# A graph layer's aggregation: edges packed 128 to a slot across rows

## The chip, the core and the metric

One NeuronCore of a Trainium2 chip runs the kernel. The metric is the device time in microseconds, from a few timed executions. One execution was also profiled; its trace covers a span that is a little shorter than its device time.

## What is computed

A graph layer on N = 1354 nodes with D = 128 features. The adjacency matrix is sparse (about 5 entries in a row; the first rows have many more, up to 77), and its entries differ from row to row. Each entry a[i, j] contributes gelu(s[i] + d[j] + b), weighted with a[i, j].

```python
s = x @ msg_w[:, :D].T
d = x @ msg_w[:, D:].T
messages = gelu(s[:, None, :] + d[None, :, :] + msg_b)          # exact gelu
aggregated = einsum('ijd,ij->id', messages, adj)                # only where adj != 0
new = concatenate([x, aggregated]) @ upd_w.T + upd_b
h = gelu(new) + x
out = layernorm(x + layernorm(h) * ln_w + ln_b)
```

## The kernel before

The rows are cut into 11 tiles of 128. x is transposed on TensorE and multiplied with the weights: d_rows goes to a table in DRAM (line 268), s_rows stays in SBUF, dT is the transposed d (line 845).

For each tile DVE finds the eight largest entries of every row and their columns (MAX8, line 540, and FIND_INDEX8, line 547). Tile 0, whose rows are full, is cut into four interleaved segments and tile 1 into two, so there are 15 segments, 115 slots in all. A slot holds one entry of each of the tile's 128 rows. GpSimd (POOL) gathers the table row of each slot's entry with an indirect DMA, one per slot (line 317). DVE adds s (line 585), ACT applies Gelu (line 386), DVE makes a diagonal matrix of the weights (line 728), and TensorE adds the product of both into the tile's sum in PSUM (line 930). Every row's diagonal entry is one of its slots.

A row with more entries than its slots hold is left over. ACT counts each tile's entries with Abs and Sign (lines 372 and 377, two tiles in lines 353 and 349), DVE compares (line 613) and lists the rows in chunks of 32. One indirect DMA on POOL loads their adjacency rows (line 326). For each pair of rows, TensorE spreads the row over 128 partitions (line 903), ACT computes Gelu over all 1354 columns (line 408), and DVE multiplies and sums in thirds (line 700).

The end runs in four groups of tiles: ACT copies the sums (line 418), TensorE multiplies them with the update weights (line 939), ACT applies Gelu (line 424), DVE centres (lines 761 to 765) and normalises twice (lines 773 to 779, with a square root on ACT, line 431), and each group is stored. The groups' additions, centring and norms alternate on DVE, so that a group can be finished before the next one's gathers have landed.

Each engine runs its own program in order, written out by hand; semaphores tie them together. What stands behind a waiting instruction on the same engine waits too.

Of the kernel before, what the change touches and what calls it, by code (L numbers as in the profile page):

```python
# [15 lines left out]
P = 128  # L34
BANK = 512
SLOTS = 8
# [3 lines left out]
def layer(nc, x, adj, msg_w, msg_b, upd_w, upd_b, ln_w, ln_b, out):  # L40
# [5 lines left out]
    SEGS_OF_TILE = [4, 2] + [1] * (TILES - 2)  # L46
    TILE_OF_SEG = [t for t in range(TILES) for _ in range(SEGS_OF_TILE[t])]
    SEGS = len(TILE_OF_SEG)
    FIRST_SEG = [TILE_OF_SEG.index(t) for t in range(TILES)]
    SPLIT_TILES = 2  # L50
    NC = -(-N // 4) * 4
    BANKS = -(-NP // BANK)
    TPB = BANK // P
    THIRDS = [(0, -(-N // 3)), (-(-N // 3), 2 * -(-N // 3)), (2 * -(-N // 3), N)]
    STREAMS = 3
    CHUNK = 32
    MAX_CHUNKS = -(-N // CHUNK)

    SLOTS_OF_SEG = [7 if t == 1 or t >= TILES - 3 else SLOTS for t in TILE_OF_SEG]
    FIRST_SLOT = [sum(SLOTS_OF_SEG[:seg]) for seg in range(SEGS + 1)]  # L60


    CUT = {SEGS_OF_TILE[0]: 5, SEGS - 1: 5}
    PIECES = [(seg, lo, hi) for seg in range(SEGS)
              for lo, hi in (((0, CUT[seg]), (CUT[seg], SLOTS_OF_SEG[seg])) if seg in CUT else ((0, SLOTS_OF_SEG[seg]),))]
    SEG_END = [max(p for p in range(len(PIECES)) if PIECES[p][0] == seg) + 1 for seg in range(SEGS)]

    LANDED = [16 * sum(b - a for _, a, b in PIECES[p % STREAMS:p + 1:STREAMS]) for p in range(len(PIECES))]
    assert FIRST_SLOT[SEGS] * P <= TILES * NC
    HEAVY_AT = SEG_END[SEGS_OF_TILE[0]] - 1  # L70
    EARLY_DIAGS = 3
    EARLY = 2

    GROUPS = [(0, 4), (4, 7), (7, 9), (9, 10), (10, 11)]
    NORMS = [(0, 4), (4, 7), (7, 9), (9, 11)]

    CENTRED = [sum(hi <= b for _, hi in GROUPS) for _, b in NORMS]
    MOMENTS = [n for k, m in enumerate(CENTRED) for n in (m + k, m + k + 1)]
    assert max(b - a for a, b in GROUPS) <= TPB

    GROUP_END = [SEG_END[FIRST_SEG[b - 1] + SEGS_OF_TILE[b - 1] - 1] for _, b in GROUPS]

    with ExitStack() as ctx:  # L86
# [6 lines left out]
        def sem(name):  # L93
            return ctx.enter_context(nc.semaphore(name))


# [5 lines left out]
        msgb_bc = sb("msgb_bc", [P, D], F32)  # L102
# [6 lines left out]
        adj_sb = sb("adj_sb", [P, TILES, NC], F32)  # L109
# [3 lines left out]
        identb = sb("identb", [P, P], BF16)  # L113
# [4 lines left out]
        sel = sb("sel", [P, CHUNK], BF16)  # L118
        zerob = sb("zerob", [1, BANK], BF16)

        top_w = sb("top_w", [P, SEGS, SLOTS], F32)
        top_j = sb("top_j", [P, SEGS * SLOTS], U32)
        g = sb("g", [P, FIRST_SLOT[SEGS], D], F32)

        diag = adj_sb[:, :, :].rearrange("p t n -> p (t n)")[:, 0:FIRST_SLOT[SEGS] * P].rearrange(
            "p (k q) -> p k q", q=P)

        nnz = sb("nnz", [P, TILES], F32)
        held = sb("held", [P, SEGS, SLOTS], F32)
        n_held = sb("n_held", [P, TILES], F32)  # L130
        heavy = sb("heavy", [P, TILES], F16)
        light = sb("light", [P, TILES], F32)
# [9 lines left out]
        counts = sb("counts", [1, 2], I32)  # L142

        pick = sb("pick", [P, TILES, CHUNK], F32)
        picked = sb("picked", [P, TILES, CHUNK], F32)
        id_sum = sb("id_sum", [P, CHUNK], F32)
        id_rep = sb("id_rep", [P, P // CHUNK, CHUNK], F32)
        spread = sb("spread", [P, NP], BF16)
        row_id = sb("row_id", [P, 1], F32)
        row_ix = sb("row_ix", [P, 1], I32)  # L150
        arow = sb("arow", [P, N], F32)
        part = sb("part", [P, N], BF16)
        sTh = sb("sTh", [P, CHUNK], F32)
        msg = sb("msg", [P, 2, N], F32)
        sum3 = sb("sum3", [P, 3, CHUNK], F32)
        aggh = sb("aggh", [P, P // CHUNK, CHUNK], F32)
        agghT = sb("agghT", [P, D], F32)
        agg_part = sb("agg_part", [P, D], BF16)

        aggS = sb("aggS", [P, NP], F32)  # L160
        h = d_rows
        xb = sb("xb", [P, TILES, D], F32)
        y = sb("y", [P, TILES, D], F32)
# [12 lines left out]

        def new_bank(k):

            return work((k + 3) % 4)
# [5 lines left out]
        adj_pad = sem("adj_pad")  # L185
        consts = sem("consts")
# [7 lines left out]
        adj_head = [sem(f"adj_head{t}") for t in range(SPLIT_TILES)]  # L194
        adj_in = [sem(f"adj_in{u}") for u in range(STREAMS)]
# [5 lines left out]
        sel_half = sem("sel_half")  # L201
        starts_ready = sem("starts_ready")
        top_done = sem("top_done")
        found = sem("found")
        idx_ready = sem("idx_ready")
        cleared = sem("cleared")
        abs_done = sem("abs_done")
        nnz_ready = sem("nnz_ready")
        list_step = sem("list_step")
# [18 lines left out]
        aggh_ready = sem("aggh_ready")
# [24 lines left out]
        def _(sp):  # L253
# [25 lines left out]
            for u in range(STREAMS):  # L279
# [3 lines left out]
                if rows < P:  # L283
                    sp.wait_ge(adj_pad, 2)
# [691 lines left out]
```

## Time and profile before

| what | us |
|---|---|
| median of 3 runs | 191.58 |
| lowest and highest | 190.92, 192.81 |
| the profiled execution | 190.92 |
| its span in the trace | 189.1 |
| busy: DVE, POOL, PE, ACT | 142.3, 125.4, 103.0, 92.7 |

The page's busy line gives each engine's share of the span. The chain that ended last is followed back from the last instruction, at each step to what released it. In the timeline and the groups, L317 is line 317, "x" counts instructions, PE is TensorE, and a bracket names what an engine waited for. One fp32 matmul is recorded as two instructions; PEclk is the granted clock as a share of 2.4 GHz.

### The profile page before, as it was taken

How to read it: one execution, taken by the hardware profiler on the slowest of the kernel's cores; microseconds unless marked ns; L12 is line 12 of the kernel's file. 1: busy time of each engine (PE TensorE's matmuls, PEld its weight loads, DVE VectorE, ACT ScalarE, POOL GpSimd, SP SyncE). 2: the span in 40 equal slices, each digit the busy share in tenths (PEclk: the TensorE clock that was granted, in tenths of full speed). 3: DMA queues.
4: the chain of work that ended last, by engine and by line, in shares of the span. 5: the costliest groups of instructions: out<-in, count | busy, mean ns of one | idle time of the engine just before them, and what ended most of it. 6: DMA issues, size and time to landing. Idle time of an engine off the chain costs nothing.

```text
span 189.1 us, 1938 instructions
## 1 busy us (share of the span) xinstructions
PE 103.0 (54%) x436; PEld 70.7 (37%) x436; DVE 142.3 (75%) x351; ACT 92.7 (49%) x105; POOL 125.4 (66%) x123
## 2 busy tenths in 40 slices
PE   0897460000019920698998749339869570917620
PEld 0794130000019920111111129329857370816610
DVE  6699999999989238799999979996049504865442
ACT  2259999958400413688787600038214322655240
POOL 3004777777878878877777788888777778777000
PEclk9999855555555585555555555966999967585555
DMA  5959999221011151111211121111122312232100
GB/s 143 325 168 339 369 382 304 103 93 56 28 56 47 42 182 36 42 56 56 55 50 48 56 57 31 28 42 29 54 56 57 103 51 56 49 89 57 42 0 22
DMA packets 10350, 18.23 MB, mean 96 GB/s; under 512 B 2263, under 2 KB 7020, under 8 KB 10342
## 3 DMA queue, kind: packets, MB, share of 16 engines
q0 software_dynamic: 3824, 8.24, 16.2%
q1 hardware_dynamic: 6154, 9.67, 14.6%
q10 hardware_dynamic: 364, 0.23, 0.5%
q8 instruction: 3, 0.05, 0.1%
q14 instruction: 5, 0.04, 0.1%
HBM read 16.72 MB, written 1.41 MB: 96 GB/s over the span
## 4 chain that ended last, share of the span: by engine, by line
POOL 59%; issue 19%; PE 7%; DMA 7%; ACT 3%; DVE 3%; POOLq 1%; SPq 0%; DVEq 0%
POOL g L317 58%; PE aggp L930 4%; DMA xt<-in_x_dram 3%; DMA g<-d_table,top_j 3%; PE aggp L829 2%; DMA d_table<-d_rows 1%; DVE g L585 1%; PE work_ps L821 1%; ACT g L386 1%; POOLq L86 1%; ACT L471 1%; DVE y L779 1%; POOL arow L326 0%; ACT sd L431 0%; PE work_ps L939 0%
## 5 line engine op out<-in xcount | busy, mean ns | idle before, releaser
L317 POOL DMA_INDIRECT g<-d_table,top_j x115 | 122.8, 1068 | 48.4 <-issue 34.1
L930 PE MATMUL aggp<-adj_sb,g 128*128 128x128 f32 x230 | 41.6, 360 | 22.2 <-ACT g L386 22.2
L930 PEld LDWEIGHTS aggp<-adj_sb,g 128*128 128x128 f32 x230 | 39.7, 270 | 24.1 <-ACT g L386 23.8
L386 ACT ACTIVATE g<-g 128x1024 f32<-128x1024 f32 (+3 forms) x17 | 15.7, 925 | 44.5 <-DVE g L585 44.2
L585 DVE TENSOR_TENSOR g<-g,s_rows 128x1024 f32<-128x1024 f32 (+3 forms) x17 | 17.4, 1054 | 25.6 <-DMA g<-d_table,top_j 25.3
L903 PE MATMUL work_ps<-part,sel 128*128 128x452 bf16 (+1 forms) x54 | 27.7, 558 | 12.8 <-issue 9.5
L700 DVE SCALAR_TENSOR_TENSOR msg<-msg,work_ps 128x452 f32<-128x452 f32 (+1 forms) x54 | 30.1, 621 | 2.4 <-PE work_ps L903 1.4
L408 ACT ACTIVATE msg<-dT,sTh 128x1354 f32<-128x1354 f32 x18 | 25.5, 1423 | 6.4 <-DVE msg L700 6.2
L547 DVE FIND_INDEX8 top_j<-top_w,adj_sb 128x8 uint32<-128x1356 f32 (+2 forms) x15 | 18.9, 1261 | 0.0
L540 DVE MAX8 top_w<-adj_sb 128x8 f32<-128x1356 f32 (+2 forms) x15 | 18.7, 1250 | 0.0
L903 PEld LDWEIGHTS work_ps<-part,sel 128*128 x54 | 5.6, 106 | 34.5 <-issue 21.2
L728 DVE TENSOR_TENSOR adj_sb<-ident,top_w 128x1024 f32<-128x1024 f32 (+1 forms) x15 | 16.5, 1172 | 0.2
L873 PE MATMUL small<-heavy,below 128*128 128x11 f16 x1 | 0.2, 191 | 24.8 <-DVE heavy L613 24.8
L873 PEld LDWEIGHTS small<-heavy,below 128*128 128x128 f16 x1 | 0.1, 105 | 25.1 <-DVE heavy L613 25.1
L377 ACT ACTIVATE msg<-msg 128x1354 f32<-128x1354 f32 x6 | 7.9, 1319 | 0.0
L372 ACT ACTIVATE msg<-adj_sb 128x1354 f32 x6 | 7.7, 1328 | 0.4 <-ACT y L377 0.4
L418 ACT COPY aggS<-aggp 128x128 f32<-128x128 f32 (+3 forms) x5 | 2.0, 393 | 9.5 <-PE aggp L930 9.5
L939 PE MATMUL work_ps<-wT,aggS 128*128 128x128 f32 x22 | 4.8, 354 | 1.8 <-ACT aggS L418 1.8
L821 PE MATMUL work_ps<-ident,xt 128*128 128x128 f32 x11 | 2.8, 428 | 5.2 <-DVE sel L499 4.4
L860 PE MATMUL work_ps<-updb,ones_row 1*128 1x128 f32 (+3 forms) x10 | 4.6, 547 | 1.4 <-DVE wT L574 1.4
L372 ACT ACTIVATE y<-adj_sb 128x1354 f32 x3 | 4.0, 1325 | 2.2 <-DMA adj_sb<-in_adj_dram 2.2
L391 ACT COPY sTh<-work_ps 128x32 f32<-128x32 f32 x1 | 0.2, 185 | 9.6 <-PE work_ps L883 9.6
(126 smaller groups left out, 136.4 us busy)
## 6 DMA issues: line engine op xcount, KB each, us to landing
adj_sb<-in_adj_dram SPq DMA_DIRECT2D x10, 677.0 KB, 6.2
g<-d_table,top_j POOLq DMA_INDIRECT x115
xt<-in_x_dram SPq DMA_DIRECT2D x2, 256.0 KB, 4.5
d_table<-d_rows SPq DMA_DIRECT2D x2, 256.0 KB, 2.3
adj_sb<-in_adj_dram SPq DMA_DIRECT2D x1, 391.4 KB
out_dram<-y SPq DMA_DIRECT2D x1, 256.0 KB
d_table<-d_rows SPq DMA_DIRECT2D x1, 192.0 KB, 2.6
out_dram<-y SPq DMA_DIRECT2D x1, 192.0 KB
```

What stands on the lines that cost most here:

```text
L317: pool.indirect_dma_start(g[:, FIRST_SLOT[seg] + k, :], None, table, bass.IndirectOffsetOnAxis(top_j[:, n:n + 1], 0)).then_inc(g_in[u], 16)
L372: nc.scalar.activation(scratch[u], adj_sb[:, bass.ds(t, 1), 0:N].rearrange("p o n -> p (o n)"), ACT.Abs).then_inc(abs_done, 1)
L377: nc.scalar.activation(scratch[u - 1], scratch[u - 1], ACT.Sign, accum_out=nnz[:, bass.ds(t - 1, 1)]).then_inc(nnz_ready, 1)
L386: nc.scalar.activation(gs, gs, ACT.Gelu).then_inc(gelu_done, 1)
L408: nc.scalar.activation(msg[:, e, :], dT[:, 0:N], ACT.Gelu, bias=sTh[:, bass.ds(r, 1)]).then_inc(msg_ready, 1)
L540: v.max(top_w[:, seg, :], segment(seg)[0]).then_inc(top_done, 1)
L547: ins = v.max_index(tj, top_w[:, seg, :], weights)
L585: v.tensor_tensor(gs, gs, s_rows[:, t, :].unsqueeze(1).broadcast_to([P, hi - lo, D]), ALU.add).then_inc(added, 1)
L700: v.scalar_tensor_tensor(msg[:, e, lo:hi], msg[:, e, lo:hi], 1.0, work(k)[:, 0:hi - lo], ALU.mult, ALU.mult, accum_out=sum3[:, k, bass.ds( ...
L728: v.tensor_tensor(diag[:, FIRST_SLOT[seg]:FIRST_SLOT[seg] + n, :], ident[:, :].unsqueeze(1).broadcast_to([P, n, P]), top_w[:, seg, 0:n].un ...
L903: pe.matmul(work(k)[:, 0:hi - lo], sel[:, bass.ds(r, 1)].broadcast_to([P, P]), part[:, lo:hi], start=True, stop=True).then_inc(row_ps[k], 1)
L930: ins = pe.matmul(aggp[:, t * P:(t + 1) * P], g[:, n, :], diag[:, n, :], start=False, stop=(k == hi - 1), skip_group_check=True)
```

## The change

Four things are changed together.

The search. The diagonal is masked out of each tile by POOL (`clear_diagonal`, 11 multiplications with a mask of 128 x 128) before DVE searches it. Tile 0 is now cut into 14 contiguous slices of growing width, tile 1 into two, and the others stay whole: 25 units, in 7 packs. The tiles are loaded without the pacing waits, in the order 2, 3, 4, 0, 1, 5 to 10.

The packing. The first k entries of each row of a unit (0, 1 or 2) keep a slot of their own: 18 base slots. What a row has beyond these, up to eight, is packed with the other rows' into e shared slots of 128 positions. TensorE makes prefix sums over the rows (`offsets`); DVE writes for each shared slot which row stands at which position (`rows`, two operations per unit); a matmul with that mask brings the entry's weight and column to its position (`find`); DVE selects them (`edges`); POOL gathers (32 shared slots, so with the 18 base slots 50 gathers). TensorE adds s by a matmul with the mask and the gathered rows by one with the identity (`slots`), ACT applies Gelu, TensorE transposes the mask (`rows_T`), ACT weights it (`spread_weights`, one pass per slot), and TensorE sums (`sum_slots`).

The diagonal. Its entries are loaded by a strided DMA; its message gelu(s + d) is made for all rows by 11 more matmuls onto s and a Gelu (`own`), and summed by 11 matmuls (`sum_own`).

Leftover rows and the end. An adjacency row is loaded by SP as a broadcast to 128 partitions, into two buffers that are reused; DVE multiplies its full width at once. The loop stands after all packs but the last pieces, and centring and norms of all four groups stand after it.

```diff
-    SEGS_OF_TILE = [4, 2] + [1] * (TILES - 2)
+    TILE_ORDER = [2, 3, 4, 0, 1, 5, 6, 7, 8, 9, 10]
+    UNITS = [(t, 0, N) for t in (2, 3, 4)]
+    UNITS += [(0, CUTS0[k], CUTS0[k + 1]) for k in range(PARTS)]
+    UNITS += [(1, 0, CUT1), (1, CUT1, N)]
+    UNITS += [(t, 0, N) for t in (5, 6, 7, 8, 9, 10)]
+    PACKS = [(0, 3, 2, 2), (3, 10, 0, 1), (10, 17, 0, 1), (17, 19, 1, 2), (19, 21, 1, 2), (21, 23, 2, 1), (23, 25, 2, 1)]
...
+            with sp.Fori(0, chunks) as c:
...
+                        sp.wait_ge(row_used, c * CHUNK + r + 1)
+                        sp.dma_start(a_row[e], adj[bass.ds(row, 1), :].broadcast_to([P, N])).then_inc(a_row_in[e], 16)
...
+            clear_diagonal(0, 3)
             pool.wait_ge(table_out, 16 * BANKS)
-            gather(0, HEAVY_AT)
...
+            gather_base(0)
+            clear_diagonal(3, 5)
+            gather(0)
+            clear_diagonal(5, 8)
+            gather(1)
+            clear_diagonal(8, TILES)
+            gather(2)
+            for p in range(3, NPK):
+                gather_base(p)
+                gather(p)
...
+            for n in range(3):
+                count(n)
+            for k in range(BANKS):
+                act.wait_ge(s_ps, k + 1)
+                nc.scalar.copy(s_rows[...], work(k)[...]).then_inc(s_ready, 1)
+            for k in range(BANKS):
+                act.wait_ge(own_ps, k + 1)
+                nc.scalar.activation(g_own[...], work(k)[...], ACT.Gelu).then_inc(own_gelu, 1)
...
+            count(3)
+            spread_weights(0)
+            spread_weights(1)
+            count(4)
+            gelu_base(0)
+            spread_weights(2)
+            spread_weights(3)
+            count(5)
+            gelu_slots(0)
...
+            for u in range(a, b):
+                v.tensor_scalar(rows_of[...], iota1[:, 0:e * P], off_ps[:, u:u + 1], None, ALU.is_gt)
+            for u in range(a, b):
+                v.scalar_tensor_tensor(rows_of[...], iota1[:, 0:e * P], end[:, u:u + 1], rows_of[...], ALU.is_le, ALU.mult)
...
-            for k in range(len(NORMS)):
-                    add_s(GROUP_END[k], GROUP_END[k + 1])
-                for m in range(CENTRED[k - 1] if k else 0, CENTRED[k]):
-                    centre(m)
+            for k in range(len(GROUPS)):
+                centre(k)
+            for k in range(len(GROUPS)):
                 norms(k)
...
+            for k in range(BANKS):
+                pe.wait_ge(s_ready, k + 1)
+                for t in range(a, b):
+                    pe.matmul(work(k)[...], xT[...], wT[:, 1, :], start=False, stop=True)
...
+            offsets(1, 0, 3)
...
+            find(0)
+            rows_T(0)
+            rows_T(1)
+            offsets(2, 3, 17)
+            find(1)
+            rows_T(2)
+            find(2)
+            sum_base(0)
+            slots(0)
+            rows_T(3)
+            slots(1)
+            sum_slots(0)
+            offsets(3, 17, 19)
...
+            rows_T(9)
+            slots(7)
+            sum_own()
+            prepare(0)
+            sum_slots(7)
+            sum_base(5)
+            heavy_rows()
+            new_start(0)
+            new_start(1)
+            slots(8)
+            slots(9)
+            sum_slots(8)
+            sum_base(6)
+            sum_slots(9)
...
```

## Rows read from the trace of the kernel before

**Rows 1.** The page: its span, and busy time of each engine.
```profile
span 189.1 us, 1938 instructions
...
PE 103.0 (54%) x436; PEld 70.7 (37%) x436; DVE 142.3 (75%) x351; ACT 92.7 (49%) x105; POOL 125.4 (66%) x123
```

**Rows 2.** The page: the chain that ended last, by engine.
```profile
POOL 59%; issue 19%; PE 7%; DMA 7%; ACT 3%; DVE 3%; POOLq 1%; SPq 0%; DVEq 0%
```

**Rows 3.** Timeline of POOL, first and last gather: start, us, engine, line, operation.
```profile
16.03 1.09 POOL L317 DMA_INDIRECT g<-d_table,top_j  x1 [13.70 <-DMA d_table<-d_rows]
...
173.84 0.94 POOL L317 DMA_INDIRECT g<-d_table,top_j  x1 [0.30 <-issue]
```

**Rows 4.** Timeline of DVE, the search.
```profile
9.08 0.76 DVE L540 MAX8 top_w<-adj_sb 128x8 f32<-128x339 f32 x1
...
17.58 0.86 DVE L540 MAX8 top_w<-adj_sb 128x8 f32<-128x678 f32 x1
...
25.72 1.55 DVE L540 MAX8 top_w<-adj_sb 128x8 f32<-128x1356 f32 x1
...
28.73 1.55 DVE L540 MAX8 top_w<-adj_sb 128x8 f32<-128x1356 f32 x1
```

**Rows 5.** Timeline of ACT, a copy of 512 columns and the counting.
```profile
11.93 0.59 ACT L341 COPY d_rows<-aggp 128x512 f32<-128x512 f32 x1 [1.12 <-PE aggp L829]
...
14.48 2.56 ACT L353 ACTIVATE msg<-adj_sb 128x1354 f32<-128x1354 f32 x2
...
24.66 1.33 ACT L372 ACTIVATE y<-adj_sb 128x1354 f32 x1
...
27.19 1.33 ACT L377 ACTIVATE y<-y 128x1354 f32<-128x1354 f32 x1
```

**Rows 6.** Timeline of DVE, operations of 128 columns.
```profile
2.70 0.28 DVE L484 TENSOR_SCALAR ident<-iota,ids 128x128 f32<-128x128 f32 x1
...
161.15 0.88 DVE L765 SCALAR_TENSOR_TENSOR y<-d_rows,mv,lnw_bc 128x128 f32<-128x128 f32 x3
```

**Rows 7.** Timeline of TensorE (PE).
```profile
15.17 2.53 PE L845 MATMUL aggp<-xT,wT 128*128 128x512 f32 x6
...
56.45 4.88 PE L883 MATMUL work_ps<-pick,s_rows 128*128 128x32 f32 x22
...
136.29 3.74 PE L930 MATMUL aggp<-adj_sb,g 128*128 128x128 f32 x32
...
176.70 3.35 PE L930 MATMUL aggp<-adj_sb,g 128*128 128x128 f32 x14 [2.52 <-ACT g L386]
```

**Rows 8.** Windows: length; busy of PE, PEld, DVE, ACT, POOL; PEclk; DMA.
```profile
134.00:140.00 6.00, 5.33 (x46) 4.97 (x44) 0.33 (x1) 1.18 (x2) 4.48 (x6) 1.00 0.19 52
170.00:174.00 4.00, 3.65 (x16) 3.23 (x15) 1.94 (x9) 2.13 (x5) 2.99 (x4) 0.50 0.19 49
```

**Rows 9.** Groups, timeline and DMA issues: the leftover rows' work and load.
```profile
L408 ACT ACTIVATE msg<-dT,sTh 128x1354 f32<-128x1354 f32 x18 | 25.5, 1423 | 6.4 <-DVE msg L700 6.2
...
72.35 1.57 DVE L686 TENSOR_TENSOR arow<-arow,part 128x1354 f32<-128x1354 f32 x1
...
arow<-in_adj_dram,row_ix POOLq DMA_INDIRECT x1, 4.9
```

**Rows 10.** Timeline of DVE, first and last operation of the leftover rows' list.
```profile
53.71 0.52 DVE L647 TENSOR_TENSOR pick<-place,iota 128x352 f32<-128x352 f32 x1 [0.37 <-DVE place L637]
...
56.70 0.15 DVE L670 TENSOR_SCALAR row_ix<-small 128x1 int32<-128x1 f32 x1
```

**Rows 11.** Timeline, centring and normalising three tiles, and the last store.
```profile
159.50 0.55 DVE L761 TENSOR_TENSOR d_rows<-d_rows,xt 128x384 f32<-128x384 f32 x1
...
162.21 0.18 DVE L755 RECIPROCAL rstd<-sd 128x3 f32<-128x3 f32 x1 [0.18 <-ACT sd L431]
...
165.00 0.90 DVE L779 TENSOR_SCALAR y<-y,mv,rstd 128x128 f32<-128x128 f32 x3
...
186.10 0.53 ACTq L475 DMA_DIRECT2D out_dram<-y  x1
```

More of the change, by code:

```diff
@@ L60, in layer @@
[L60 to L78, printed above, removed]
+    TILE_ORDER = [2, 3, 4, 0, 1, 5, 6, 7, 8, 9, 10]
+    PARTS = 14
+    CUTS0 = [0] + [max(TOP, round(N * (k / PARTS) ** 2)) for k in range(1, PARTS)] + [N]
@@ new lines, in _ @@
+            OFF_COUNT = [1, 2, 2, 3, 4, 5, 6]
+            search(0, 3)
+            count_entries(0, 3, 2)
+            largest(3)
+            largest(4)
+            fit_one(0)
+            positions(0)
+            entries(0)
+            rows(0)
+            columns(3)
+            largest(5)
+            columns(4)
+            largest(6)
+            edges(0)
+            for u in range(5, 17):
+                if u + 2 < 17:
+                    largest(u + 2)
+                columns(u)
+                if u == 8:
+                    base_weights(0)
+                if u == 15:
+                    add_base(0)
+                if u == 11:
@@ new lines, in _ @@
+            largest(17)
+            fit_many(3, 17, 1, 0)
+            positions(1)
+            entries(1)
+            rows(1)
+            columns(17)
+            edges(1)
+            positions(2)
+            entries(2)
+            rows(2)
+            largest(18)
+            edges(2)
+            columns(18)
+            count_entries(17, 19, 1)
+            largest(19)
+            fit_many(17, 19, 2, 1)
+            positions(3)
+            entries(3)
+            rows(3)
+            columns(19)
@@ new lines, in heavy_rows @@
+            def heavy_rows():
+                pe.wait_ge(chunks_ready, 1)
+                chunks = pe.value_load(counts[0:1, 0:1], min_val=1, max_val=MAX_CHUNKS)
+                with pe.Fori(0, chunks) as c:
+                    pe.wait_ge(sums_ready, c * 2 + 2)
+                    pe.sem_inc(passed, 1)
+                    pe.transpose(sumsT_bank, sums[:, :], ident[:, :]).then_inc(sumsT_ps, 1)
+                    pe.wait_ge(sumsT_ready, c + 1)
+                    for k in range(BANKS):
+                        w = min(BANK, NP - k * BANK)
+                        ins = pe.matmul(aggp[:, k * BANK:k * BANK + w], sumsT[:, :], spread[:, k * BANK:k * BANK + w],
+                                        start=False, stop=False, skip_group_check=True)
+                    ins.then_inc(agg_ready, 1)
+                    with pe.If(c + 1 < chunks):
+                        prepare(c + 1)
+                    pe.end_ifs()
@@ new lines, in _ @@
+            sum_slots(4)
+            sum_slots(5)
+            sum_base(3)
+            rows_T(8)
+            slots(6)
+            offsets(6, 23, 25)
+            find(6)
+            pe.wait_ge(heavy_ready, 1)
+            pe.matmul(within, below[:, :], heavy[:, :], start=True, stop=True)
+            pe.matmul(total, ones16[:, :], heavy[:, :], start=True, stop=True).then_inc(places_ps, 1)
+            sum_slots(6)
+            sum_base(4)
+            rows_T(9)
+            slots(7)
+            sum_own()
```

1015 lines of the change are left out of this document (563 added, 452 removed).

## The prediction

> **What bounds the kernel now.** I read the page's busy line and chain first. POOL is busy 125 of 189 us, and the chain that ended last is 59% POOL [rows 1, 2]. The timeline of POOL says what that is: gathers of 128 table rows each, from 16.0 to 173.8 us [rows 3]. There are 115, with one other indirect load among them, so one step is 157.8 / 115 = 1.37 us. Hence the other engines' work before 174 us mostly costs nothing: the 18 leftover rows (the Gelu of line 408 ran 18 times [rows 9]) are worked off while gathers go on. What follows the last gather (175 us) is a tail of one tile.
>
> So the change removes 65 × 1.37 = 89 us from the bounding queue. It wins that only if nothing else takes so long, and it moves much work onto DVE, TensorE and ACT, with hand-overs between them. After it POOL needs 50 × 1.37 = 69 us. The 11 diagonal masks come on top; no row shows one, and I bound it between nothing and one gather step, so 69 to 84 us, spread over some 100 us. I cost the masks at nothing, since POOL waits for DVE anyway; the first stands ahead of the first search, at most 1.4 us. ACT's 43 new scalings of 128 columns, about 0.25 us each from the 0.59 of a 512-wide copy [rows 5], are 11 us beside DVE's work; I count them only where a sum waits for them. The tile loads without pacing and the strided load of the diagonal cost nothing either: each tile lands before DVE reaches it, and the diagonal is first used near 113 us; without that cover DVE would wait for the load as long as it is late.
>
> **The new chain, worked out.** DVE now decides when each pack can go on, so I follow its program and stop wherever it waits.
>
> Prices: one whole tile costs 28.73 - 25.72 = 3.0 us for MAX8 with FIND_INDEX8 [rows 4]. MAX8 takes 0.86 us on 678 columns and 1.55 on 1356, so about 0.16 us + 1.03 ns a column; tile 0 in 14 slices costs 2 × (14 × 0.16 + 1.4) = 7.3 us, tile 1 in two 3.4. A small linked operation costs 0.25 us: lines 647 to 670, 12 instructions, take 56.85 - 53.71 = 3.1 [rows 10]. A 128-wide compare is 0.28 us, a 128-wide fused multiply 0.88 / 3 = 0.29 [rows 6]. TensorE has two prices, because its granted clock is 1.00 of 2.4 GHz in one stretch and 0.50 (1.2 GHz) in another, with the same work [rows 8]: a slot's matmul, recorded as two instructions, is 3.74 / 16 = 0.23 us in the first and 3.35 / 7 = 0.48 in the second; 1408 moving columns took 2.5 us early on, which I double for the lower clock; and a selection matmul, nearest to line 883, takes 4.88 / 11 = 0.44, or half that at the higher [rows 7].
>
> *To the first prefix sum.* DVE's first search began at 9.1 us [rows 4]; three tiles and the counting, 9.7 us, make it ready near 20, as the masks come ahead. The sum (offsets) stands on TensorE behind the diagonal's 11 matmuls and the dT matmuls, and these wait for ACT to copy s. ACT now first counts three tiles: from 14.5 us at 27.19 - 24.66 = 2.5 each, so 22.2, and the first copy of 512 columns is 0.6 [rows 5]. From 22.8 TensorE needs 11 × 0.23 + 2.5 = 5 us or 11 × 0.48 + 5 = 10: 28 to 33 us. It has idled before, so I start it at the lower clock: 32. DVE stands for 12 us.
>
> *Packs 0 to 2.* Pack 0: about six small operations and six 256-wide ones for the row masks, 4 us; six selection matmuls 1.4 to 2.7; four operations for the edges 1.0: 39. The rest of tile 0's search, 5.8, base weights and base addition at 1.0 each, counting and the next slice 1.6: 48. Packs 1 and 2 each: small operations 1.0, 14 row masks 7 × 0.57 = 4, seven selection matmuls 1.6 to 3.1, edges 1.0, the searches partly in their shadow; then count and tile 5's MAX8: 69.
>
> *The second stall.* The next prefix sum stands on TensorE behind pack 0: 6 base matmuls, slots, transposes, then ACT's weights, a whole tile count (2.5) and the Gelu (0.6), then 4 more matmuls. From 65 us this is 9 us at the higher clock and 14 at the lower: 74 or 79; I take 75, so DVE waits 6 us.
>
> *Packs 3 to 6.* DVE runs per pack 3.0 for a tile's search, 3.0 for the next, 1 to 2 for row masks, some 12 small operations (3), and base work 0.5: 10 us each, and 4 for the last, which has only its masks and edges. Between them waits of 0 (higher clock) to 4 us (lower) for the prefix sum; ACT's last two counts stop it 2 us. I take 4 in all: 75 + 3 × 10 + 4 + 4 = 113, and with the edges' matmuls 115 (bounds 111, 126).
>
> *Leftover rows.* Counted on the inputs by the rule of each kernel, 18 rows are left over before (the trace's 18) and 3 after, so two pairs, four passes. The prefix and the list take 2 + 3 us [rows 10], but the row ids stand on TensorE behind slots and the 11 diagonal sums: 125 (119 to 140). A row is now a 693 KB broadcast load; the nearest row is the one gather of 128 adjacency rows, 4.9 us to landing [rows 9]. Two buffers, so two rounds: 1.2 to read the ids (about the price of five small operations), 4.9, one 1354-wide pass of two operands on DVE 1.6 [rows 9], again 4.9, and two multiplies 3.2: 16 us, 141. The trace never shows a load from SP of this shape; half of 4.9 gains 5 us, twice costs 10. By the Trainium skill ("DMA: Bandwidth & Descriptors", the anatomy of one DMA) a transfer costs a fixed 2 us plus its bytes at 436 GB/s, an estimate of 3.6 us here, which would take the sum down 2.6 us. The gather's 4.9 us is above it; I keep the row.
>
> *What is left on TensorE.* Only then come the leftover sums' 1408 columns (2.5 or 5), both first update starts (512 and 384 columns at rank one and seven 128-wide matmuls: by the prices 3.2 or 6.6 together), and the last two pieces' slots with Gelu and sums (4.6 or 8.3), after 1.5 for the transpose: 12 or 21. I take 14: 155.
>
> *The tail.* Before, three of four groups were normalised under the gathers; now all are at the end, and DVE does them in turn. Centring three tiles takes 161.15 + 0.88 - 159.50 = 2.5 us [rows 6, 11], so 9.5 for eleven; it starts 3 us after the sums (a copy of 0.6, four matmuls, a Gelu pass of 0.6 [rows 5, 7], hand-overs). Normalising three tiles takes 165.90 - 162.21 = 3.7 [rows 11], so about 14 for eleven in four groups; the store and end 189.1 - 186.1 = 3.0 [rows 1, 11]. 3 + 9.5 + 14 + 3 = 29.5; at the lower clock the centring waits about 2 more. End: 185. From the last sum today, 176.70 + 3.35 [rows 7], to the end are 9 us, so this edit gives back 20.
>
> Outside the span lie 190.92 - 189.1 = 1.8 us: 187 us, against 190.92 of the profiled execution and 191.58, the median. The 89 us from POOL are nearly all spent again: 12 and 6 us of stalls, 16 of row loads with nothing beside them, 20 of tail, and selection arithmetic on DVE.
>
> **Rivals.** *TensorE at 1.2 GHz throughout.* The upper bounds chain up: 33, 79, 126, 140, rows 157, 178, tail 31, so 209 in the span and 211 us, slower. For it: bursts of two to five us between waits is what DVE's order asks for, and the trace has 0.50 with TensorE busy 3.65 of 4.00 us [rows 8]. Against: in that order long stretches follow each other without a gap, above all if it is slow. It decides once the stages lose 4 us more than I gave them. The Trainium skill ("TensorE: Matmul & The Clock Gate", on oscillation in real kernels) says that short bursts parted by waits start each time at the lower rate again; by that rule this rival is the outcome. The trace agrees only in part: slot bursts with 0.67 us of waits between them, 5.33 busy of 6.00, also ran at 1.00 [rows 8].
>
> *TensorE at 2.4 GHz from the first edges on.* The lower bounds: 28, 74 less what pack 1 and 2 gain (2), 109, 118, 134, 146, 29.5: 175.5, so 177 us. Against it: the same idle stretches.
>
> *Hand-overs cost more than the sum has.* Some 60 steps pass between engines; 0.2 us more at each is 12 us: 199. The row loads at twice 4.9 come to 197.
>
> *The change doesn't do what it says:* if rows overflow the slots, each further pair costs 4.9 + 2 × 1.6, 8 us; at 18 rows, 7 more pairs, 244 us. The count speaks against it.
>
> *The gathers still bound:* their 69 us begin at 16 and would end near 119 with DVE's waits; they are hidden under the leftover rows. No time of its own.
>
> **How the numbers follow.** My sum 0.40, 180 to 192 around 187; all at the higher clock 0.16; all or mostly at the lower 0.22; hand-overs or row loads dearer 0.20; overflow 0.02. A measurement here can tell about 1% from no change. Below 189.7 lies two thirds and more of the first (0.29), the second (0.16) and a little of the others (0.05): faster 0.50. Within 1%: 0.15. Above 193.5: 0.35. The range that leaves about 0.1 on either side is 175 to 206; the likeliest case's own is 180 to 192.
>
> **What would show it.** After: POOL under half busy and no longer the chain; DVE idle some 12 us before its first use of the prefix sums, released by PE, and some 6 before that of tile 1; four passes of the 1354-wide Gelu, with DVE waiting about 5 us for a row load twice; about 30 us from the last aggregation matmul to the end; granted clock between 0.6 and 0.8. Wrong if the first prefix sum lands before 27, if the row loads take 3 us, or if the clock is near either level all through.

## The result, and the profile after

The changed kernel takes 181.77 us (median of four runs, 181.66 to 184.03) against 191.73 us for the kernel before beside it: a ratio of 0.9505, 95% interval 0.9418 to 0.9593, 10 us or 5.0% faster. The forecast was 187.0, or 2.4%. The profiled execution has a span of 179.9 us; with the 1.8 us outside it that is the median. Some executions of a kernel take over 1.5% longer than its fastest; they are left out of the medians below, so that one execution of the run with the delayed prefix sums is left, and the profile of the combined version without fillers is of such a slow execution (169.22 us).

The page of the changed kernel: span, busy time of each engine, and the chain that ended last by engine. These answer [rows 1, 2].

```profile
span 179.9 us, 1857 instructions
...
PE 103.0 (57%) x491; PEld 82.2 (46%) x491; DVE 107.8 (60%) x380; ACT 71.3 (40%) x129; POOL 57.0 (32%) x82
...
DVE 34%; PE 34%; ACT 11%; issue 9%; DMA 8%; SPq 1%; DVEq 0%
```

POOL's busy time fell from 125.4 to 57.0 us and POOL has left the chain; DVE and TensorE share it now. The timeline of POOL, first mask, first gather, mask of tile 0 and last gather, answers [rows 3]:

```profile
11.09 0.41 POOL L334 TENSOR_TENSOR adj_sb<-adj_sb,off_ident 128x128 f32<-128x128 f32 x1 [1.13 <-DMA adj_sb<-in_adj_dram]
...
15.57 1.12 POOL L344 DMA_INDIRECT g_base<-d_table,top_j  x1 [1.83 <-DMA d_table<-d_rows]
...
22.95 0.82 POOL L334 TENSOR_TENSOR adj_sb<-adj_sb,off_ident 128x128 f32<-128x128 f32 x2
...
108.35 0.95 POOL L351 DMA_INDIRECT g<-d_table,edge_j  x1 [0.30 <-issue]
```

The gathers end at 109.3 us and not at 174.8. But 70.6 us follow them, where before 14.3 did. DVE's timeline says what decides the order of the work until then. The first row is the search of tile 0, then the counts and fits of packs 0, 3, 4, 5 and 6, the row numbers of the leftover rows, three of the four passes over them (they answer [rows 9]), and the first operation of the tail:

```profile
23.52 0.25 DVE L583 MAX8 top_w<-adj_sb 128x8 f32<-128x8 f32 x2 [3.96 <-POOL adj_sb L334]
...
30.13 0.16 DVE L619 TENSOR_TENSOR full<-nnz,cnt 128x3 f32<-128x3 f32 x1 [6.36 <-PE work_ps L991]
...
71.58 0.15 DVE L630 TENSOR_REDUCE cnt<-cnt 128x1 f32<-128x2 f32 x1 [7.04 <-PE work_ps L991]
...
82.21 0.14 DVE L619 TENSOR_TENSOR full<-nnz,cnt 128x2 f32<-128x2 f32 x1
...
92.45 0.16 DVE L619 TENSOR_TENSOR full<-nnz,cnt 128x2 f32<-128x2 f32 x1 [0.17 <-PE work_ps L991]
...
103.24 0.16 DVE L619 TENSOR_TENSOR full<-nnz,cnt 128x2 f32<-128x2 f32 x1 [1.87 <-ACT scratch L393]
...
105.74 0.17 DVE L688 TENSOR_TENSOR same<-small,slot_pos 128x16 f32<-128x16 f32 x1 [0.70 <-PE small L1001]
...
117.05 0.14 DVE L844 COPY row_id<-small 32x1 f32<-32x1 f32 x1 [6.11 <-PE small L1076]
...
123.84 1.57 DVE L860 SCALAR_TENSOR_TENSOR adj_sb<-adj_sb 128x1354 f32<-128x1354 f32 x1 [3.36 <-DMA adj_sb<-in_adj_dram]
...
129.79 1.57 DVE L860 SCALAR_TENSOR_TENSOR adj_sb<-adj_sb 128x1354 f32<-128x1354 f32 x1 [2.63 <-DMA adj_sb<-in_adj_dram]
...
131.56 1.57 DVE L860 SCALAR_TENSOR_TENSOR adj_sb<-adj_sb 128x1354 f32<-128x1354 f32 x1 [0.19 <-DMA adj_sb<-in_adj_dram]
...
153.40 0.69 DVE L898 TENSOR_TENSOR d_rows<-d_rows,xt 128x512 f32<-128x512 f32 x1 [18.50 <-ACT d_rows L455]
```

The figure in brackets is how long DVE stood before the row, and who released it. L619 and L630 are the first operations that need a pack's prefix sum ("fits" below). Three long stalls end on TensorE (6.36, 7.04 and 6.11 us), and one of 18.50 on ACT's Gelu of the first update. TensorE's timeline shows what fills that last one, and two windows show its clock there; they answer [rows 7, 8]:

```profile
133.34 0.37 PE L1087 MATMUL small<-ident,sums 128*32 128x128 f32 x1 [10.42 <-DVEq L863]
...
134.08 5.05 PE L1091 MATMUL aggp<-adj_sb,sumsT 32*128 32x512 f32 x6 [0.37 <-DVE sumsT L865]
138.94 1.91 PE L1058 MATMUL work_ps<-updb,ones_row 1*128 1x512 f32 x2
...
144.35 1.65 PE L1062 MATMUL work_ps<-wT,xT 128*128 128x128 f32 x6
...
151.13 0.61 PE L1033 MATMUL aggp<-spread_w,g 128*128 128x128 f32 x4
```
```profile
135.00:140.00 5.00, 5.00 (x8) 1.99 (x6) 0.00 (x0) 0.00 (x0) 0.00 (x0) 0.50 0.00 0
...
150.00:155.00 5.00, 3.94 (x30) 3.48 (x28) 1.56 (x5) 1.87 (x4) 0.00 (x0) 0.96 0.00 0
```

From the last pass (133.1) to the last sum (151.7) TensorE works almost without a break, at a granted clock of 0.50 (1.2 GHz) until shortly before the end, and 7.1 us of it (138.94 to 146.00) are the two update starts (lines 1058 and 1062), which need nothing of the passes. Stage by stage, forecast against trace:

| up to | forecast | trace | length, forecast | length, trace |
|---|---|---|---|---|
| first prefix sum used | 32 | 30.1 | 32 | 30.1 |
| packs 0 to 2, tile 5's MAX8 | 69 | 64.5 | 37 | 34.4 |
| second stall | 75 | 71.6 | 6 | 7.1 |
| edges of pack 6 | 115 | 106.6 | 40 | 35.0 |
| numbers of the leftover rows | 125 | 117.2 | 10 | 10.6 |
| four passes | 141 | 133.1 | 16 | 15.9 |
| rest of TensorE | 155 | 151.7 | 14 | 18.6 |
| tail | 185 | 179.9 | 30 | 28.2 |

The whole comes out 5 us earlier: 5.0 in packs 3 to 6, 2.6 in packs 0 to 2, and 1.9 and 1.8 at the two ends, less 4.6 behind the passes, 1.1 in the second stall and 0.6 for the numbers of the leftover rows.

### The profile page after: what moved, and what is told of

The parts are those of the page before. It is cut to its first block, busy times and chain, and to the rows that moved or that the text cites. A ratio compares the mean times of both kernels' runs of the same rounds, so it can differ in the third digit from the quotient of the medians.

```text
span 179.9 us, 1857 instructions
## 1 busy us (share of the span) xinstructions
PE 103.0 (57%) x491; PEld 82.2 (46%) x491; DVE 107.8 (60%) x380; ACT 71.3 (40%) x129; POOL 57.0 (32%) x82
## 4 chain that ended last, share of the span: by engine, by line
DVE 34%; PE 34%; ACT 11%; issue 9%; DMA 8%; SPq 1%; DVEq 0%
PE small L1001 5%; DMA adj_sb<-in_adj_dram 5%; ACT scratch L391 4%; DVE top_j L588 4%; DVE rows_of L678 4%; PE aggp L1033 4%; DMA xt<-in_x_dram 3%; DVE rows_of L671 3%; DVE stats L882 3%; PE work_ps L980 3%; PE aggp L1091 3%; PE work_ps L1021 3%; PE aggp L1044 3%; DVE top_w L583 2%; PE work_ps L1024 2%
## 5 line engine op out<-in xcount | busy, mean ns | idle before, releaser
L351 POOL DMA_INDIRECT g<-d_table,edge_j x32 | 31.7, 990 | 36.1 <-DVE edge_j L693 28.3
L583 DVE MAX8 top_w<-adj_sb 128x8 f32<-128x1354 f32 (+16 forms) x25 | 19.1, 771 | 4.4 <-POOL adj_sb L334 4.3
L1001 PEld LDWEIGHTS small<-listed,rows_of 128*128 128x128 f32 x64 | 10.6, 253 | 23.9 <-issue 20.9
L588 DVE FIND_INDEX8 top_j<-top_w,adj_sb 128x8 uint32<-128x1354 f32 (+16 forms) x25 | 19.2, 772 | 0.0
L344 POOL DMA_INDIRECT g_base<-d_table,top_j x17 | 16.2, 954 | 6.7 <-issue 4.9
L1033 PE MATMUL aggp<-spread_w,g 128*128 128x128 f32 x64 | 13.4, 377 | 3.3 <-ACT g L410 3.3
L393 ACT ACTIVATE scratch<-scratch 128x1354 f32<-128x1354 f32 x11 | 14.7, 1332 | 0.3
L391 ACT ACTIVATE scratch<-adj_sb 128x1354 f32<-128x1354 f32 x11 | 14.6, 1330 | 0.0
L1033 PEld LDWEIGHTS aggp<-spread_w,g 128*128 128x128 f32 x64 | 11.9, 274 | 3.8 <-ACT g L410 3.7
L1021 PEld LDWEIGHTS work_ps<-s_rows,rows_of 128*128 128x128 f32 x64 | 12.6, 281 | 1.1 <-issue 1.0
L1021 PE MATMUL work_ps<-s_rows,rows_of 128*128 128x128 f32 x64 | 13.1, 365 | 0.0
```

The lines of the kernel that those rows point to most:

```text
L344: pool.indirect_dma_start(g_base[:, BASE_SLOT[p] + (u - a) * k + m, :], None, table, bass.IndirectOffsetOnAxis(col, 0)).then_inc(base_in[p ...
L351: pool.indirect_dma_start(g[:, s, :], None, table, bass.IndirectOffsetOnAxis(edge_j[:, s:s + 1], 0)).then_inc(slot_in[n], 16)
L391: nc.scalar.activation(scratch[:, n % 2, :], adj_sb[:, t, :], ACT.Abs).then_inc(abs_done, 1)
L393: nc.scalar.activation(scratch[:, n % 2, :], scratch[:, n % 2, :], ACT.Sign, accum_out=nnz[:, t:t + 1]).then_inc(nnz_ready, 1)
L583: v.max(top_w[:, u, :], adj_sb[:, t, lo:hi]).then_inc(top_done, 1)
L588: v.max_index(top_j[:, u * TOP:(u + 1) * TOP], top_w[:, u, :], adj_sb[:, t, lo:hi]).then_inc(found, 1)
```

## The experiments

All times are medians, beside the kernel before on the same chip (190.5 to 191.3 us). The changed kernel itself is taken at its 181.8; its own four executions go from 181.66 to 184.03, so a difference of 2 us from it doesn't stand clear of the noise, and there the length of a stage in the trace says more.

**Behind the passes: clock or order?** Two fillers keep TensorE at work while it waits for the leftover rows.

```
     sum_base(5)
+    pe.wait_ge(slot_gelu, 8)
+    for _ in range(38):          # 53 in the second
+        pe.matmul(work(0)[:, 0:P], ident[:, :], s_rows[:, 0, :], start=True, stop=True)
     heavy_rows()
```

> 38 matmuls of 128 columns that nobody reads are put on TensorE after its sums of slots 7 and pack 5, while it has nothing to do during the four passes over the leftover rows (123 to 133 us in the trace of the changed kernel). Theory A: the stage from the last pass to the last summing matmul (133.1 to 151.7, 18.6 us at granted clock 0.50) is long because TensorE idled in front of it; with the clock at 1.00 its matmuls take about 0.6 of that, the stage about 10 to 11 us, the end about 173 to 175 us. Rival B: the stage is long for what waits in it (loads of weights, Gelu, the order of the sums) whatever the clock; the end stays within 1% of 181.8, and the stage within 1 us of 18.6.

Measured: 180.04 us (179.28 and 180.79), no gain that is clear of the noise. The fillers ended at 129.9 us, and the windows of this run (the two after the ratio of time are TensorE's matmuls and weight loads; the granted clock stands third from the end) show what happened in the 3.8 us without work and just behind:

```profile
132.00:134.00 2.00, 0.27 (x1) 0.10 (x1) 1.49 (x3) 0.00 (x0) 0.00 (x0) 1.00 0.00 0
134.00:135.00 1.00, 0.71 (x1) 0.37 (x2) 0.82 (x2) 0.00 (x0) 0.00 (x0) 0.73 0.00 0
135.00:137.00 2.00, 2.00 (x4) 0.79 (x3) 0.11 (x1) 0.00 (x0) 0.00 (x0) 0.50 0.00 0
```

The clock was at 1.00 when the leftover sums came and fell as they began. So the run says nothing for either theory: it did not keep the clock up.

> As the first filler, with 53 unread matmuls of 128 columns in place of 38: at 0.23 us each they end at about 133.3, when the last pass ends, where those of the first filler had ended 3.8 us earlier and the clock had fallen to 0.50 again at 134.7. Theory A (TensorE's clock is why the stage behind the passes takes 18.6 us): the clock stays at 1.00, the stage takes 10 to 11 us, the end is 173 to 175 us. Rival B (what waits in the stage is not the clock): within 1% of 181.8.

Measured: 179.69 us (178.27 to 180.6), ratio 0.9418 (0.9351 to 0.9485), an interval that overlaps the changed kernel's. From the last pass (135.4 us in this execution) to the last sum (149.3) are 13.9 us, not 18.6; the row numbers came 1.8 us later here than in the changed kernel, which is why little of it reaches the end. The leftover sums ran at the high clock, 2.63 us for 5.05, and then the clock fell again, with TensorE at work:

```profile
136.22 2.63 PE L1091 MATMUL aggp<-adj_sb,sumsT 32*128 32x512 f32 x6 [0.37 <-DVE sumsT L865]
...
141.50 1.64 PE L1058 MATMUL work_ps<-updb,ones_row 1*128 1x384 f32 x2
```
```profile
138.00:140.00 2.00, 2.00 (x7) 0.92 (x6) 0.00 (x0) 0.00 (x0) 0.00 (x0) 0.96 0.00 0
140.00:145.00 5.00, 5.00 (x19) 3.70 (x18) 0.00 (x0) 0.00 (x0) 0.00 (x0) 0.50 0.00 0
```

Theory A holds for as long as the clock stayed up: the stage lost 4.7 us. Its price (8 us) was too high, since the clock did not stay. Now the order instead of the clock:

```
-    sum_base(5); heavy_rows(); new_start(0); new_start(1); slots(8)
+    sum_base(5); new_start(0); new_start(1); heavy_rows(); slots(8)
-    sTh_bank = work(3)[:, 64:64 + CHUNK]
+    sTh_bank = aggp[:, NP:NP + CHUNK]
```

> The two starting groups of the update (bias and x part of groups 0 and 1: 1.91, 1.64, 2.08 and 1.65 us at the low clock) are issued before TensorE waits for the leftover rows and not after. Theory A: every one of them stands on the path behind the last pass, so 7 us go, to 174.5 us. Rival B: the wait for the rows of the leftover sums or the slots behind them ends last anyway, and the gain is under 2 us.

> Beside the two starting groups, the sums of slots 8 and of the own edges of pack 6 are taken before the leftover rows; behind these only their three matmuls, slots 9 and its sums are left. Theory A (the order on TensorE is the cost, at whatever clock): the stage of 18.6 us falls to 7 or 8, the end to 170 to 172 us. Rival B (the clock is the cost, not the order): the work moved runs at the clock that it finds, and the stage falls by no more than the filler gains, 8 us, to about 174.

In these two the columns of s_rows for the leftover rows share a bank with the last tiles' running sums, and part of those sums is lost; times are read for the order alone. Measured: 176.42 us (ratio 0.919, 0.911 to 0.9271) and 177.33 us (0.9231, 0.9146 to 0.9317). From the last pass to the first operation of the tail the changed kernel has 20.3 us (133.1 to 153.4), the first of these 13.4 and the second 12.2. The 7 us of the starts came out of this stage as expected: they had stood on the path (the median falls by 5.4; the profiled execution ends 4.1 earlier, as its row numbers came 2.1 us later and its passes took 0.6 more). The further work moved in the second brought 1.2 more in this stage and nothing at the end (both spans are 175.8 us): the clock, at 0.50, now stayed low into the tail. The row of its second update group, with its clock:

```profile
148.18 1.65 PE L1069 MATMUL work_ps<-wT,adj_sb 128*128 128x128 f32 x6 [1.06 <-ACT adj_sb L449]
```
```profile
145.00:150.00 5.00, 3.94 (x17) 3.42 (x17) 2.01 (x10) 1.11 (x3) 0.00 (x0) 0.50 0.00 0
```

In the changed kernel the same instructions take 0.94. Both theories had a share: the order for the 8 us in this stage, the clock for the 1.4 that the second's tail took longer.

**One round of leftover rows less.**

```
- v.tensor_scalar(counts[0:1, 1:2], pairs_f, 1.0, None, ALU.max)
+ v.tensor_scalar(counts[0:1, 1:2], pairs_f, -1.0, 1.0, ALU.add, ALU.max)
```

> Left out: the last pair of leftover rows (row 456 and the pad), so two passes run and not four. Theory A: a pair costs one load that the passes wait for (4 us) and two passes of 1.4 to 1.6, about 7 us, of which 2 are spent while TensorE would wait anyway; the end is 175 to 176. The kernel before ran 18 such passes in place of 4: by the same price the change saves 14 x 3.5 = 49 us of VectorE's time there, off the path or on it. Rival B: TensorE's own work ends last there, and two passes fewer bring less than 2 us.

Measured: 177.03 us (0.9245, 0.9139 to 0.9352); from the row numbers to the last pass 11.0 us and not 16.1. Two executions only, but the stage agrees with the end (4.7 less). A round costs 5.1 us, not the 8 that the overflow rival charged: a load begins as soon as the buffer's first pass is through, and runs beside the second pass.

**The first stall.**

```
- count(0); count(1); count(2); copy s 0; copy s 1; copy s 2
+ count(0); copy s 0; copy s 1; count(1); copy s 2; count(2)
```

> On ScalarE the counts of the second and third tile (2.68 us each) are put behind the first two copies of s_rows, for which TensorE waits until 21.9 us before it can get to the first prefix sum at 29.9. Theory A: the first stall of VectorE (6.36 us, released by TensorE's prefix sum) is these counts; the prefix sum comes at 24 to 25, VectorE's packs 0 to 2 start 5 us earlier, and the end falls by 4 to 5 us to about 177. Rival B: the stall passes on: VectorE next waits for POOL's masks, for tile 0 or at the second stall (72 us), and the end stays within 1% of 181.8.

Measured: 177.77 us (177.71 to 178.04), ratio 0.9328 (0.9272 to 0.9383): 4.0 us less. TensorE's prefix sum in this version, and from DVE's timeline the same operations as above for tile 0, pack 0 and pack 3:

```profile
23.34 0.17 PE L996 MATMUL work_ps<-over,below 128*128 128x3 f16 x1
```
```profile
23.30 0.25 DVE L588 MAX8 top_w<-adj_sb 128x8 f32<-128x8 f32 x2 [3.89 <-POOL adj_sb L334]
23.64 0.16 DVE L624 TENSOR_TENSOR full<-nnz,cnt 128x3 f32<-128x3 f32 x1
...
65.62 0.15 DVE L635 TENSOR_REDUCE cnt<-cnt 128x1 f32<-128x2 f32 x1 [6.50 <-PE work_ps L996]
```

The wait for the prefix sum is gone, the count comes 6.5 us earlier, and the second stall still ends 6.0 earlier; the end keeps 4.0. The forecast placed this stall and its cause (ACT's counts ahead of its copies) rightly. What it did not see is the wait above the count: POOL's mask of tile 0 stands behind six gathers, and DVE waits 3.9 us for it. The prefix sum (to 23.51) and the mask (23.30) now come at the same time, so either alone being earlier would bring nothing more here; no run moved the mask.

**The queue ahead of the prefix sums of packs 4 to 6.**

```
+    for _ in range(8): pe.matmul(work(3)[:, 256:256 + P], ident[:, :], s_rows[:, 0, :], start=True, stop=True)
     offsets(4, 19, 21)      # and the same before offsets(5, ...) and offsets(6, ...)
```

> Eight unread matmuls (8 x 0.23 to 0.24 us, 1.9 us) are put on TensorE ahead of each of the prefix sums of packs 4, 5 and 6: the queueing that the forecast charged 4 to 6 us for and that the trace of the changed kernel doesn't show (waits of 0, 0.2 and 1.9 us). Theory A: TensorE reaches these prefix sums with little to spare, so nearly every microsecond put in front comes out at the end: 3 to 6 us, 185 to 188 us. Rival B: TensorE has several microseconds in hand at each, and the end stays within 1% of 181.8; then the forecast's charge had no ground even as a risk.

Measured: 184.16 us in the profiled execution (the other three took 187.9 to 188.78), 2.4 more than the changed kernel. DVE's fits in it:

```profile
69.87 0.15 DVE L630 TENSOR_REDUCE cnt<-cnt 128x1 f32<-128x2 f32 x1 [6.51 <-PE work_ps L991]
...
83.63 0.16 DVE L619 TENSOR_TENSOR full<-nnz,cnt 128x2 f32<-128x2 f32 x1 [2.24 <-PE work_ps L991]
...
95.63 0.16 DVE L619 TENSOR_TENSOR full<-nnz,cnt 128x2 f32<-128x2 f32 x1 [1.93 <-PE work_ps L991]
...
106.54 0.16 DVE L619 TENSOR_TENSOR full<-nnz,cnt 128x2 f32<-128x2 f32 x1 [1.88 <-ACT scratch L393]
```

From the second stall to the last fit are now 36.7 us, where the changed kernel has 31.7 (71.58 to 103.24). The second stall ended 1.7 us earlier in this execution, so of these 5.0 us the end could show 3.3, and shows 2.4: less than theory A's 3 to 6, more than B's 1%, and on one execution that is hardly above the changed kernel's slowest (184.03). The rows are plainer: packs 4 and 5 waited for what was put in front; pack 6 didn't, as it waits longer for ACT's count. So the queue that the forecast charged for is real, and in the changed kernel it is met by a hair: TensorE reaches the sums of packs 4 and 5 as DVE needs them, with under 0.2 us of waiting.

**The numbers of the leftover rows.**

```
- rows_T(9); slots(7); sum_own(); prepare(0)
+ rows_T(9); prepare(0); slots(7); sum_own()
```

> TensorE's two matmuls for the numbers of the leftover rows and the columns of s_rows for them stand before slots 7 and the sums of the diagonal, and not behind them. Theory A: VectorE's 6.1 us of waiting for these numbers are TensorE's wait for ScalarE's copies of the diagonal (110.7 to 114.0) and the 22 matmuls behind; the numbers come at 111 to 112 and not at 117.2, the loads and the four passes start 5 to 6 us earlier, and the end falls by 3 to 6 us to 176 to 179. Rival B: TensorE's sums of the diagonal then stand between the passes and the rest and take it all back; within 1% of 181.8.

Measured: 179.79 us (179.21 to 180.5), ratio 0.9405 (0.932 to 0.9489), 2.0 less, and not clear of the noise. The numbers come 6.4 us earlier, as A said, and the wait moves on:

```profile
110.70 0.14 DVE L844 COPY row_id<-small 32x1 f32<-32x1 f32 x1
...
123.08 1.57 DVE L860 SCALAR_TENSOR_TENSOR adj_sb<-adj_sb 128x1354 f32<-128x1354 f32 x1 [8.96 <-ACT adj_sb L439]
```
```profile
118.96 0.60 ACT L410 ACTIVATE g<-work_ps 128x512 f32<-128x512 f32 x1 [5.13 <-PE work_ps L1024]
...
119.97 0.18 ACT L422 COPY sTh<-work_ps 128x32 f32<-128x32 f32 x1
```

The passes' Gelu needs ACT's copy of the bias columns (line 422), and ACT stands in program order at the Gelu of slots 7 (line 410), which TensorE now makes later. The rows were loaded and lay waiting. Neither theory had named this queue.

**What POOL was worth.** The kernel before with fewer gathers, and the changed kernel with more:

```
- SLOTS_OF_SEG = [7 if t == 1 or t >= TILES - 3 else SLOTS for t in TILE_OF_SEG]
+ SLOTS_OF_SEG = [4 if seg < 5 else 3 for seg in range(SEGS)]
```

> The kernel before with 50 of its 115 gathers: four slots in each of the first five segments and three in the others; the entries behind them are dropped from the sums (that part of the result is left out), the list of 18 leftover rows is kept, and none of the changed kernel's new work is in it. POOL's gathers end at about 16 + 50 x 1.4 = 86 us and not at 175. Theory A: with the gathers off the path the kernel before would end near 140 us (its VectorE is done with searches and 18 leftover rows at about 111, its closing part takes 25 to 30), so of the 50 us that 65 gathers are worth to it the change keeps 10, and its own selection work on VectorE, TensorE and ScalarE eats 40. Rival B: something else in the kernel before ends shortly ahead of the gathers, and even with 50 of them it stays over 170 us; then the change had little to win from the start.

Measured: 150.85 us (149.81 and 151.88). Its gathers end at 100.8 us (86 expected), its leftover rows at 100.1, and the chain is no longer POOL's:

```profile
DVE 42%; PE 33%; issue 11%; ACT 7%; DMA 4%; DVEq 1%; SPq 1%; ACTq 0%
```

So to leave out 65 slots is worth 40 us, less than the 50 expected, for the closing part is 49 us long and not 25 to 30. These are not the gathers alone: the additions, Gelu, weight matrices and matmuls of these slots are gone too (DVE is busy for 124.9 us and not 142.3, TensorE for 81.5 and not 103.0). Of the 40 us the changed kernel keeps 10: to hold all edges in 50 gathers costs it about 30 us net. The work that it adds must cost more, for the version with 50 gathers still spends 31 us (69 to 100) on passes over 18 leftover rows, where the changed kernel has three; how much more is not shown.

```
  pool.indirect_dma_start(g[:, s, :], None, table, ...)
+ pool.indirect_dma_start(spare[:, s, :], None, table rows of 8, ...)
```

> In the changed kernel each of the 32 gathers of packed slots is followed by a second one with the same row numbers (8 columns wide, into a tile that nobody reads): 82 gathers, 40 us more of POOL at 1.25 us each, and POOL busy for some 97 of 180 us. Theory A: in the changed kernel POOL waits for each pack's edges and has room between them, so the end stays within 1% of 181.8. Rival B: POOL is still what TensorE's slots wait for, and the end moves by 10 us or more.

Measured: 187.07 us (185.4 to 187.72), ratio 0.9768 (0.9667 to 0.9868): 5.3 us for 40 us of POOL, between the two theories. POOL is back on the chain (28% of the span, all ahead of 103.1 us). The row where it enters, the base addition of pack 4, without a wait in the changed kernel:

```profile
107.87 0.43 DVE L722 TENSOR_TENSOR g_base<-g_base,s_rows 128x256 f32<-128x256 f32 x1 [4.80 <-issue]
```

Its gathers were issued at 104.1 and 105.3 us, against 82.0 and 83.2. Of this delay of 22 us DVE felt 4.8, so POOL had some 17 us in hand here. The gathers are off the path, but not without end.

**Together.** The reorderings of TensorE, ACT and DVE (below as the order of the calls), and then the fillers on top. The bias columns are added up in a free, already zeroed part of the running sums' bank, so nothing is lost there.

```
ACT: count(0); copy s 0; copy s 1; count(1); copy s 2; count(2)
ACT: gelu_slots(0); gelu_slots(1); count(5)
PE:  rows_T(9); prepare(0); slots(7); slots(8); sum_own(); sum_slots(7); sum_base(5)
     sum_slots(8); sum_base(6); new_start(0); new_start(1); heavy_rows(); slots(9); sum_slots(9)
DVE: prepare(0); add_base(5); add_base(6); heavy_rows()
ACT: gelu_slots(7); prepare(0); gelu_base(5); gelu_slots(8); gelu_base(6); heavy_rows(); gelu_slots(9)
```

> Together: the counts behind the copies, the count of the sixth tile behind the Gelu of slots 0 and 1, the row numbers of the leftover rows ahead of the sums of the diagonal on TensorE, and the starting groups, slots 8, and the sums of pack 6 ahead of the leftover passes. If the pieces add (5 for the first stall, 3 for the second, 3 to 6 for the row numbers, 5 for the order behind the passes), the end is 163 to 168 us; if the later stalls take the early ones back, it is that of the order alone, about 176 us.

Measured: 165.35 us, ratio 0.8669 (0.8617 to 0.8722), 16.4 us less and within the 163 to 168 of the first theory: the later stalls don't take the early ones back. The pieces that were run alone come to 11.4 (4.0 for the first stall, 2.0 for the row numbers, 5.4 for the starts). The other 5 came with what no run moved alone, the count of the sixth tile, ACT's order behind it, and slots 8 with the sums of pack 6, which had brought nothing at the end on top of the starts; how they share it is not shown.

> The combined version (165.5 us) with 16 unread matmuls of 128 columns on TensorE between the starting groups and the transposed leftover sums, so that TensorE is not idle there from 123.8 to 127.5 us. Theory A: the clock stays at 1.00, the leftover matmuls take 2.6 us and not 5.1, slots 9, its sums and the first matmuls of the update about half of 6 us: 3 to 5 us less, 160 to 163 us. Rival B: the clock falls for the length of this stage whatever stands ahead of it, as it did 4 us behind the end of the fillers in the fuller filler run: under 2 us of gain.

Measured: 158.05 us, ratio 0.8284 (0.8191 to 0.8377): 7.3 us more for 16 matmuls that nobody reads. TensorE's leftover sums and first update in this version, with the clock:

```profile
122.82 2.63 PE L1099 MATMUL aggp<-adj_sb,sumsT 32*128 32x512 f32 x6 [0.37 <-DVE sumsT L872]
...
127.73 1.16 PE L1076 MATMUL work_ps<-wT,adj_sb 128*128 128x128 f32 x8
```
```profile
120.00:125.00 5.00, 3.92 (x21) 2.40 (x19) 1.86 (x3) 0.00 (x0) 0.00 (x0) 1.00 0.00 0
125.00:130.00 5.00, 3.45 (x21) 2.30 (x19) 0.35 (x1) 1.94 (x4) 0.00 (x0) 1.00 0.00 0
```

Without the fillers the two rows read 5.06 and 1.92, at a granted clock of 0.50. From the last pass to the tail are 7.7 us (122.0 to 129.65), against 12.2 without them and 20.3 in the changed kernel. The profile without fillers is of the execution of 169.22 us: of the 11.3 us between the two traces 5.9 lie ahead of the first pass, where the two programs agree, and 4.5 in this stage, where the fillers stand. This version is 24 us faster than the changed kernel, and 33 faster than the one before.

## Why the prediction was right in kind and too high

**Right.** POOL's 65 gathers leave the bound and most of what they free is spent again, where the forecast put it: the first stall (10.3 us in two waits, 12 said), the second (7.04, 6 said), the leftover rows (15.9, 16 said), the tail (28.2, 30 said). The order of the stages was as written, and so was the releaser of every wait over 4 us. The mean granted clock of 0.70 lies in the 0.6 to 0.8 said. ACT's counts, the update starts and a round of leftover rows each moved the end when a run moved them, and the queue ahead of the prefix sums the length of its stage.

**The step that failed: packs 3 to 6.** "I take 4 in all: 75 + 3 × 10 + 4 + 4 = 113, and with the edges' matmuls 115." The trace has 35.0 us for these 40. The fits of packs 4 and 5 waited 0 and 0.17 us for their prefix sums (2 charged), that of pack 6 waited 1.87 for ACT's count (2 said), and the last edges 0.70 (2 charged): 2.7 us of waits where 6 were charged. The other packs' selection matmuls were hidden under the next tile's search. DVE's own work came to 32.3 us for 34, most of the difference in the last pack (2.6 for 4). So the step that failed is the wait for TensorE: 4 us of it were charged on a path where DVE's search hid all but 0.9. The upper bound of this term was not idle talk, as the delayed prefix sums showed (31.7 to 36.7 us). In packs 0 to 2 the 2.6 us too many all lie before pack 1: from the first count to pack 1's are 13.5 us (30.13 to 43.67) for 16, as the six small operations of pack 0 took 0.74 us and not 1.5, its six row masks 2.0 and not 2.5, and its selection 1.6 with a wait of 1.23.

**A second, opposite miss: the rest of TensorE.** The forecast gave 12 or 21 us by clock and took 14. The trace has 18.6, with the clock at 0.50 almost to the end. TensorE had by then idled 10.42 us waiting for the last pass, which the sum had in it (16 us of row loads "with nothing beside them") and did not use: the reason for taking the lower end was not there. Had this term been right, the sum would have been 9.7 us too high instead of 5: that it came as near as it did is in part luck.

**The rival of the low clock.** The Trainium skill ("TensorE: Matmul & The Clock Gate", on oscillation in real kernels) says, of short bursts parted by longer waits, that each burst starts at the low rate again. The trace agrees in part. Three windows around a burst of pack 3, which begins at 74.50 us behind 2.53 us of waiting:

```profile
74.00:75.00 1.00, 0.50 (x5) 0.54 (x5) 1.00 (x3) 0.00 (x0) 0.77 (x1) 1.00 0.05 16
...
76.00:78.00 2.00, 2.00 (x11) 2.00 (x11) 1.91 (x5) 0.69 (x3) 0.94 (x1) 0.50 0.04 8
...
79.00:82.00 3.00, 2.54 (x15) 1.62 (x13) 2.93 (x5) 2.26 (x5) 2.09 (x4) 1.00 0.15 44
```

The granted clock reads 1.00 as the burst begins, falls to 0.50 within it, and is back at 1.00 before it ends. So it is in the next burst (from 84.47; 0.50 from 86 to 89); in the one from 94.32 it stays at 0.50 until 102, and the burst at 70.31, behind 3.25 us of waiting, kept 1.00. The clock was 0.50 from 35 to 65 and from 130 to 150 us. So neither all-low (211 us) nor all-high (177) came; the high case was the nearer. The slot bursts that the prediction held against the rule, with waits of 0.67 us, are not the case that the Trainium skill speaks of there, for these waits are shorter than the work between them.

**The row loads.** The loads of the two rounds took 4.51 and 4.00 us on the chain of waits, two rows at once:

```profile
119.20 4.51 DMA adj_sb<-in_adj_dram
...
125.66 4.00 DMA adj_sb<-in_adj_dram
```

The row [rows 9] said 4.9. The fit in the Trainium skill ("DMA: Bandwidth & Descriptors", the anatomy of one DMA), which that section gives for transfers that GpSimd issues, made an estimate of 3.6 us for one row. It is lower than either, but these rows are issued by SP and two are loaded at once, and no run has one alone.

**Masks at nothing.** Each takes some 0.4 to 0.6 us, inside the bounds, but the mask of tile 0 is queued behind six gathers, and DVE stood 3.96 us for it. The price was right and the queue was missed. It cost nothing only because the prefix sum was later still; with the counts moved, the two come at the same time.

## What to carry to other kernels

When a bound goes, cost the new chain wait by wait, and ask of each whether the waiting engine has work of its own that hides it: here 6 us were charged where 2.7 came. Work that needs nothing from a late step should stand ahead of it in program order on the in-order engine: here 7 us of bias and x matmuls stood behind the passes, and moving a step to an earlier place helps only once the engine that serves it next is reordered too. An engine about to be needed at the end may be worth keeping busy: here 16 unread matmuls bought 7 us, with a granted clock of 1.00 behind them and 0.50 without.

## What the runs showed of the hardware that was not expected

- The granted clock of TensorE fell to 0.50 while its records show it at work (139 to 140 us in the fuller filler run, 5.78 of the 6.00 us from 136 to 142 busy), and it held at 1.00 from 105 to 135 us in the last version, with 3.92 and 3.45 of 5.00 us busy near the end. Busy time alone does not tell which; what does is left open here.
- In the first filler run the clock was still at 1.00 through 3.8 us without matmuls (129.9 to 133.7) and fell at about 134.5, within the first of the leftover matmuls. The burst of pack 3 above shows the same order on a smaller scale: 1.00 through the wait, and the fall behind the start of the next work.
- More gathers did not slow one another: a step on POOL stayed at 1.25 us (0.94 to 0.95 busy and 0.30 to issue) with 82 of them, 32 only 8 columns wide, as with 50.
